# Fused attention and mixture-of-experts block, one core: expert 1's inputs also assembled from an early table read plus one-hot products

## The diff under test

Expert 1 gets what expert 0 has. The early read takes the rows of experts 0 and 1 (384 rows in place of 192). VectorE normalises expert 1's early rows after `choose_expert(7)`, and makes one-hot matrices for both experts; the second set lies in the buffer `G`. TensorE adds expert 1's parts in PSUM bank B3: `far_inputs(1)` and `near_inputs(6, 1)` stand where four `warm` products were, `near_inputs(7, 1)` between `hidden(0)` and `outputs(0)`. The transpose of expert 1's rows between `outputs(0)` and `hidden(1)` is gone. The reads of the whole table are in the order 0, 1, 2, ... in place of 1, 0, 2, ...

```diff
-            sp.dma_start(far, table[0:SLOTS]....).then_inc(sem["far_in"], 16)
+            sp.dma_start(far, table[0:EARLY * SLOTS]....).then_inc(sem["far_in"], 16)
...
-            for e in (1, 0, *range(2, E)):
+            for e in range(E):
                 sp.dma_start(er[:, e], rows_of).then_inc(sem["rows_in"][e], 16)
...
# TensorE
                 output_projection(7)
-                far_inputs()
+                far_inputs(0)
                 turn_h1(7)
                 warm(1)
                 logits(7)
-                near_inputs(6)
+                near_inputs(6, 0)
                 ranks(7)
-                warm(4)
-                near_inputs(7)
+                far_inputs(1)
+                near_inputs(6, 1)
+                near_inputs(7, 0)
                 warm(1)
...
+            def far_inputs(e):
+                pe.wait_ge(sem["xe_rows"], e + 1)
                 for t, (at, n) in enumerate(HALVES):
                     for k in range(KD):
+                        mm(ps[:, early_bank(e), k * CAP + at:k * CAP + at + n], xe[0:n, e, t, k * P:(k + 1) * P],
                            cst[0:n, ident_at:ident_at + n], t == 0 and k == 0, False)
+            def near_inputs(b, e):
+                i = b + NEAR - B
+                pe.wait_ge(sem["near_oh"], EARLY * i + e + 1)
+                pe.wait_ge(sem["near_xf"], i + 1)
                 for t, n in enumerate((R, N - R)):
                     for k in range(KD):
+                        x = mm(ps[:, early_bank(e), k * CAP:(k + 1) * CAP], xn2[0:n, i, t, k * P:(k + 1) * P],
+                               hot[e][0:n, i, t, :], False, b == B - 1 and t == 1 and k == KD - 1)
...
             drain()
             hidden(0)
+            near_inputs(B - 1, 1)
             outputs(0)
-            turn_inputs(1)
             hidden(1)
# VectorE
                 if b >= B - NEAR:
+                    for e in range(EARLY):
+                        for t in range(2):
+                            x = nc.vector.tensor_scalar(hot[e][:, b + NEAR - B, t, :], const("iota"), rsm[:, 3, t:t + 1],
+                                                        float(-e * SLOTS), ALU.subtract, ALU.is_equal)
+                        x.then_inc(sem["near_oh"], 1)
...
                 scale_output(7)
-                far_rows()
+                far_rows(0)
                 residual(7)
                 shift2(7)
                 choose_expert(7)
+                far_rows(1)
                 probability(7)
                 choose_slot(7)
...
             drain()
-            expert_inputs(1)
             dve.wait_ge(sem["rows_in"][0], 16)
             expert_targets(0)
```

More of the change, by code:

```diff
@@ L39 @@
 NEAR = 2
+EARLY = 2
 CUT = 66
@@ L142, in program @@
             "r (n t d) -> r n t d", n=YB, t=2)
-        far = flat(Dx[:, :, :])[0:TS, 0:2 * COLS].rearrange("r (t c) -> r t c", t=2)
-        hot = flat(qsg[:, :, :])[0:R, 0:NEAR * 2 * CAP].rearrange("r (n t c) -> r n t c", n=NEAR, t=2)
+        far = flat(Dx[:, :, :])[0:TS, 0:EARLY * 2 * COLS].rearrange("r (n t c) -> r n t c", n=EARLY, t=2)
+        hot = [flat(x[:, :, :])[0:R, 0:NEAR * 2 * CAP].rearrange("r (n t c) -> r n t c", n=NEAR, t=2) for x in (qsg, G)]
         ix = sb("ix", [TS, E, 2], U32)
@@ L206, in _ @@
             sp.wait_ge(sem["eDx"], B)
-            sp.dma_start(far, table[0:SLOTS].rearrange("(t r) d -> r t d", t=2)).then_inc(sem["far_in"], 16)
+            sp.dma_start(far, table[0:EARLY * SLOTS].rearrange("(n t r) d -> r n t d", n=EARLY, t=2)).then_inc(sem["far_in"], 16)
             store_h1(B - 1)
@@ L625, in turn_inputs, with early_bank @@
                 x.then_inc(sem["xeT_ps"], 1)
-            def far_inputs():
-                pe.wait_ge(sem["xe_rows"], 1)
+            def early_bank(e):
+                return B3 if e else B0
+            def far_inputs(e):
+                pe.wait_ge(sem["xe_rows"], e + 1)
                 for t, (at, n) in enumerate(HALVES):
                     for k in range(KD):
-                        mm(psB[:, 0, k * CAP + at:k * CAP + at + n], xe[0:n, 0, t, k * P:(k + 1) * P],
+                        mm(ps[:, early_bank(e), k * CAP + at:k * CAP + at + n], xe[0:n, e, t, k * P:(k + 1) * P],
                            cst[0:n, ident_at:ident_at + n], t == 0 and k == 0, False)
-            def near_inputs(b):
-                pe.wait_ge(sem["near_oh"], b + NEAR - B + 1)
-                pe.wait_ge(sem["near_xf"], b + NEAR - B + 1)
+            def near_inputs(b, e):
+                i = b + NEAR - B
+                pe.wait_ge(sem["near_oh"], EARLY * i + e + 1)
+                pe.wait_ge(sem["near_xf"], i + 1)
                 for t, n in enumerate((R, N - R)):
                     for k in range(KD):
-                        x = mm(psB[:, 0, k * CAP:(k + 1) * CAP], xn2[0:n, b + NEAR - B, t, k * P:(k + 1) * P],
-                               hot[0:n, b + NEAR - B, t, :], False, b == B - 1 and t == 1 and k == KD - 1)
+                        x = mm(ps[:, early_bank(e), k * CAP:(k + 1) * CAP], xn2[0:n, i, t, k * P:(k + 1) * P],
+                               hot[e][0:n, i, t, :], False, b == B - 1 and t == 1 and k == KD - 1)
                 if b == B - 1:
@@ L951, in keep_inputs @@
             def keep_inputs(e):
-                keep(e, flat(xeT[:, :, :]), psB[:, 0, 0:KD * CAP], sem["xeT_ps"], sem["xeT"])
+                keep(e, flat(xeT[:, :, :]), ps[:, B3 if e == 1 else B0, 0:KD * CAP], sem["xeT_ps"], sem["xeT"])
             def keep_outputs(e):
@@ L1345, in normalise, with far_rows @@
                 x.then_inc(sem["xe_rows"], 1)
-            def far_rows():
+            def far_rows(e):
                 dve.wait_ge(sem["far_in"], 16)
                 dve.wait_ge(sem["QET_ps"], 2 * B)
-                normalise(0, far)
+                normalise(e, far[:, e])
             def expert_inputs(e):
```

## What the kernel has to compute

```python
h = _L0_tok_ref(x, W, b); h = concatenate([h, txt], 1)
h = h + attn(layernorm(h))
h = h + ffn(layernorm(h))

def ffn(x):                        # 8 experts, 256 -> 1024 -> 256, cap = 8*177/8 = 177
    probs = softmax(xf @ Wr); eidx = argmax(probs); p_tok = probs[eidx]
    rank = position of the token among those of its expert, in token order
    keep = rank < cap              # later tokens of a full expert are dropped
    xe = xf[dispatch]              # (E, cap, 256)
    ye = maximum(xe @ W1, 0) @ W2
    y[dispatch] += ye * (p_tok * valid)
```

## Where the time went without the edit

| | |
|---|---|
| median of 3 runs | 336.34 us (335.83 to 336.63) |
| the profiled execution's own time | 333.81 us |
| its span in the trace | 331.5 us |
| granted TensorE clock, mean of the span | 0.973 |
| PE busy | 293.5 us (89%) |
| VectorE busy | 182.1 us (55%) |
| ScalarE busy | 147.6 us (45%) |
| GpSimd busy | 128.4 us (39%) |

### One profiled run, no edit

How to read it: one execution, slowest core, us unless ns; L and a number is a source line. 1 busy time by engine, 2 the same in 40 slices (tenths; PEclk the granted TensorE clock), 3 DMA queues, 4 the chain that set the end, 5 groups by cost and what they waited for, 6 DMA issues and landing times.

```text
span 331.5 us, 7320 instructions
## 1 busy us (share of the span) xinstructions
PE 293.5 (89%) x3024; PEld 260.1 (78%) x3024; DVE 182.1 (55%) x433; ACT 147.6 (45%) x282; POOL 128.4 (39%) x100
## 2 busy tenths in 40 slices
PE   4984888998899999999999799798978999999990
PEld 2674787877788788788878598586878999999990
DVE  2523586796897997987987956885203011101111
ACT  1158286565665756755665633133213222332210
POOL 6006354272574673863762560233700222112222
PEclk9998799999999999999999989799999999999997
DMA  7999600000001001011010010021229856650001
GB/s 232 266 336 424 285 4 2 2 5 19 2 6 41 5 11 39 2 19 32 0 32 19 20 17 15 1 45 38 38 68 316 350 170 257 217 190 21 22 12 31
DMA packets 17706, 29.90 MB, mean 90 GB/s; under 512 B 7449, under 2 KB 13702, under 8 KB 15626
## 3 DMA queue, kind: packets, MB, share of 16 engines
q1 hardware_dynamic: 9858, 25.21, 22.9%
q0 software_dynamic: 7040, 2.92, 4.1%
q10 hardware_dynamic: 776, 1.30, 1.2%
HBM read 23.46 MB, written 5.98 MB: 89 GB/s over the span
## 4 chain that ended last, share of the span: by engine, by line
PE 51%; DVE 14%; DMA 9%; issue 8%; ACT 7%; POOL 6%; SPq 3%; POOLq 1%; DVEq 0%; ACTq 0%
PE ps L231 45%; DMA table<-rows,slot 5%; ACT qsg L706 4%; DVE uT L977 3%; DMA wrs<-in_wr 3%; POOL table L1437 2%; PE ps L327 2%; DVE PAs L1070 1%; SPq L184 1%; PE ps L264 1%; ACT nl L706 1%; DVE st L1091 1%; PE ps L672 1%; POOL sT L1395 1%; PE ps L366 1%
## 5 line engine op out<-in xcount | busy, mean ns | idle before, releaser
L1437 POOL DMA_INDIRECT table<-rows,slot x16 | 33.4, 2087 | 31.4 <-issue 28.0
L1494 POOL DMA_INDIRECT out<-eDx,ix x16 | 15.4, 965 | 73.9 <-DVE ix L1358 59.4
L1365 DVE SCALAR_TENSOR_TENSOR eDx<-ps,PAs 96x256 f32<-96x256 f32 (+1 forms) x16 | 7.0, 475 | 63.6 <-PE ps L672 63.6
L231 PE MATMUL ps<-gab,w1s 128*128 128x177 f32 x256 | 40.0, 314 | 0.8 <-issue 0.6
L231 PE MATMUL ps<-ST,w2s 128*128 128x177 f32 x256 | 40.1, 313 | 0.0
L231 PEld LDWEIGHTS ps<-gab,w1s 128*128 128x128 f32 x256 | 38.8, 190 | 1.3 <-issue 1.3
L1395 POOL TENSOR_TENSOR sT<-cst,sf 128x712 f32<-128x712 f32 x8 | 16.4, 2048 | 58.7 <-ACT sf L706 58.7
L231 PEld LDWEIGHTS ps<-ST,w2s 128*128 128x128 f32 x256 | 38.6, 189 | 0.0
L231 PEld LDWEIGHTS ps<-QET,ST 64*89 64x89 f32 (+1 forms) x640 | 24.4, 148 | 8.6 <-DVE PAs L1070 4.4
L231 PE MATMUL ps<-QET,ST 64*66 64x66 f32 (+2 forms) x640 | 26.9, 231 | 4.5 <-DVE PAs L1070 3.2
L977 DVE TENSOR_TENSOR PAs<-ps,maskP 89x1068 f32<-89x1068 f32 x16 | 20.3, 1267 | 10.7 <-PE ps L231 10.2
(11 more groups left out here) (140 smaller groups left out, 625.0 us busy)
## 6 DMA issues: line engine op xcount, KB each, us to landing
w1s<-in_w SPq DMA_DIRECT2D x8, 1024.0 KB, 6.7
w2s<-in_w SPq DMA_DIRECT2D x8, 1024.0 KB, 7.0
table<-zero SPq DMA_DIRECT2D x1, 1560.0 KB, 13.0
PAs<-table SPq DMA_DIRECT2D x8, 195.0 KB, 4.0
w2s<-in_patches ACTq DMA_DIRECT2D x2, 441.0 KB, 8.5
w1s<-in_tok_w SPq DMA_DIRECT2D x2, 384.0 KB, 3.9
out<-rows SPq DMA_DIRECT2D x8, 89.0 KB
out<-rows SPq DMA_DIRECT2D x8, 88.0 KB
```

What stands on the lines that cost most here:

```text
L231: return nc.tensor.matmul(o, lhsT, rhs, start=start, stop=stop)
L1365: x = nc.vector.scalar_tensor_tensor(out=yo[0:n, e % YB, t, :], in0=psB[0:n, 2, t * D:(t + 1) * D], scalar=er[0:n, e, t, C_PROB:C_PROB + 1 ...
L1437: nc.gpsimd.indirect_dma_start(out=table, out_offset=bass.IndirectOffsetOnAxis(ap=slot[:, par, t:t + 1], axis=0), in_=rows[:, par, t, :], ...
L1494: nc.gpsimd.indirect_dma_start(out=out_rows, out_offset=bass.IndirectOffsetOnAxis(ap=ix[0:n, e, t:t + 1], axis=0), in_=yo[0:n, e % YB, t, ...
```

## Expected

From about 236.6 us on the kernel was taken as bound by TensorE except for one hole: 4.0 us gained, less 1.0, 0.8 and 1.3, gives 0.9 us faster, 335.4 us, range 334.6 to 336.7.

## Measured

The edit cost 0.7% of the run time.

| | before | after |
|---|---|---|
| median of 31 runs | 336.7 us (334.77 to 340.31) | 339.91 us (337.48 to 343.93) |
| ratio, 95% interval | | 1.007 (1.0048 to 1.0092) |
| the profiled execution's own time | 333.81 us | 340.66 us |
| its span | 331.5 us | 338.4 us |
| mean granted TensorE clock of the span | 0.973 | 0.947 |

The ratio compares undisturbed executions only; the medians count all. The kernel became slower by 0.7%, about 2.4 us, where 0.9 us faster had been forecast. Single executions of either kernel spread over several microseconds, so one profile against another shows where time went, and only the ratios show how much.

A forecast was written before the change was run, and what follows sets the result against it.

The forecast's parts named there:

- The hole of 4.0 us between the experts goes, one-hot products of 1.3 us come in there.: Between experts 0 and 1: the 4.0 us hole goes, transpose included; near_inputs(7, 1) before outputs(0) costs 1.3 us.
- The wait does not come back at expert 2.: At expert 2: rows normalised by about 252.5 us, TensorE asks for them at about 254.6, so no wait.
- The doubled read lands 1.0 us later.: Early read, 195 to 390 KB: lands in 3.4 us instead of 2.4, delaying router, one-hots and hidden(0) about 1.0.
- The additions after ranks(7) cost 0.8 us.: After ranks(7): turning and a one-hot product replace four idle-filling products, VectorE's extra 0.73 us delays them; 0.8 us later.
- The sum, 0.9 us faster.: Whole path to expert 1: 4.0 us gained, less 1.0, 0.8 and 1.3, gives 0.9 us faster.
- The path to the slower side: Early read lands 2 us later, VectorE's 0.73 us counts fully: 4.8 us against 4.0, 337.1 us; chance of slower 0.10.
- The rival, that the added work as such outweighs the hole: Ahead of hidden(0): two added products and VectorE's normalising, 1.74 us, outweigh the 4.0 us; from the experiments, no chance given.

## Review

### Why the prediction was wrong

The main cause of the slower time is TensorE's granted clock. The change made TensorE wait longer for the early read, ahead of the turning of expert 0's rows (0.67 us in the profile of before, 1.44 after). It also took out the four dense idle-filling products behind ranks(7), so that TensorE there has expert 1's lighter products and, at full clock, a second wait, of 1.18 us, for VectorE to normalise expert 1's rows. The engine then went into the one-hot products and into hidden(0) at 1.2 GHz. In the changed kernel's profile it stayed there for 13.6 us.

The measurement that shows it filled both waits and undid nothing of the change: three idle-filling products ahead of the turning of expert 0's early rows, and three between ranks(7) and the turning of expert 1's. From the turning of expert 1's early rows to expert 1's first product went 19.96 us in the changed kernel (237.48 to 257.44), against 15.09 (237.10 to 252.19) for the same instructions with both waits filled, where the clock was 1.00: turning 2.00 against 1.07, one-hot products 2.65 and 2.57 against 1.41 and 1.37, hidden(0) 6.65 against 5.06. The ratio to the kernel before went from 1.007 (1.0048 to 1.0092) to 0.9939 (0.9892 to 0.9987), some 4.4 us, and the mean clock of the executions from 0.951 to 0.970 in the middle.

Point by point:

- **The hole of 4.0 us between the experts goes, one-hot products of 1.3 us come in there.** Right. From hidden(0) to hidden(1) were 13.90 us before (236.62 to 250.52) and 10.92 (241.27 to 252.19) in the changed kernel with both waits filled: 2.98 gained, 4.0 less 1.3 being 2.7.
- **The wait does not come back at expert 2.** Right: its rows were normalised by 255.91 us, before expert 1's first product at 257.44; with both waits filled they were ready at 255.94 and wanted at 257.44.
- **The doubled read lands 1.0 us later.** Right in size: from its issue to the use of its rows were 2.40 us before, 3.14 after, and 3.43 in the kernel with both waits filled.
- **The additions after ranks(7) cost 0.8 us.** Too small by half. From the early rows' turning to hidden(0) were 8.28 us before (228.34 to 236.62) and 10.00 (231.27 to 241.27) with both waits filled, 1.72 more at full clock. The missing microsecond fits VectorE's normalising of expert 1's rows: in the changed kernel two operations of 1.42 and 0.39 us in place of two of 0.40, for which TensorE stood idle for 1.18 us in the profile with only the first wait filled. The longer one began while GpSimd was busy with a dispatch (234.95 to 236.99) and ended 0.1 us behind it; with the second wait filled alone, where the pair fell between two dispatches, it took 0.73, and with expert 1's work moved behind hidden(0), where it began 0.22 us ahead of one, 0.72. The Trainium skill, "SBUF — State Buffer", section "SBUF: two separate sides", says that a VectorE operation in a two-port mode and a GpSimd operation share one pair of ports as an exclusive lock: whichever starts first has it for the whole instruction, and the other waits. The trace agrees for the pair that began behind GpSimd, but no run took GpSimd's work away to show it.
- **The sum, 0.9 us faster.** The step that failed was to add durations of full clock for products whose surroundings the change rewrote; the clock was a term put at nothing without a reason, and in the changed kernel's profile it was 4.87 us (19.96 less 15.09). By the corrected terms there was nearly nothing to win: 2.98 less 1.72 less 1.0 is 0.2 to 0.3, and from the read's issue to expert 1's first product the profile with both waits filled says 25.13 us, that of before 25.37. On top of that the change brought the fall of the clock. The four idle-filling products were counted as an idle time to be used, when they also helped to hold the clock: with three such products back in that place, and nothing ahead of the turning of expert 0's rows, the ratio was 1.001 and the clock was whole again ahead of hidden(0). That is one profile; no run took them out alone and saw the clock fall there.
- **The path to the slower side** was named as a late read and VectorE's extra time in full, 337.1 us. VectorE's part did happen and a read 2 us later did not; neither is what made the measured 2.4 us.

The rival, that the added work as such outweighs the hole, falls with two runs: with all of that work in place and the waits filled the kernel was faster than the changed one by 1.3% and no slower than the one before, and with expert 1's parts moved behind hidden(0), and the four idle-filling products back, it stayed at 1.0066 (1.0024 to 1.0108). In the profile of the latter the clock was at half for 6.8 us, behind a wait of 1.82 us for the doubled read.

Which wait weighs more was not separated. The doubled read alone, in the kernel before, gave 1.0018 (0.9978 to 1.0058), so the longer first wait is unlikely to be the whole cause. With the first alone filled the ratio was 1.0034 (0.9985 to 1.0083) and the clock fell in the second; with the second alone filled it was 1.001 (0.9968 to 1.0051) and the clock fell after the first; only with both filled did it hold in the profile. With the early read split in two, expert 0's rows first, the ratio was 1.0033 (0.9994 to 1.0072), with a wait of 1.20 us left and the clock at half for 13.7 us.

Open is why the kernel with both waits filled gains 0.6% when its own stretch is only 0.2 us shorter than in the one profile of before. The mean clocks (0.970 against 0.961 in the middle, and 0.973 in that one profile) say that other executions of before lost more clock. Two variants of it show places where that can be. With the doubled read alone the clock was at half for 6.8 us from 232 on, which cost 3.07 us. With light products in place of the four dense ones it fell in the hole itself, at the end of a wait of 3.08 us, and hidden(1) took 7.46 us in place of 5.05; the change takes that hole away. That either happens in the kernel before itself was not seen. Nor is the 0.6% itself firm: counting all executions, the means are 336.8 and 337.3 us.

### What to carry to other kernels

Products that only keep TensorE busy are part of the schedule: when a change puts real work in their place, see what the new order leaves as waits and refill those, above all just before a long dense stretch, which then starts at half speed. Price such a change at both clock levels (one fall of 6.8 us cost 3.07 us here), not only at the one that the profile of before happens to show, and look at the mean clock of all executions beside their times. An operation that goes onto VectorE beside GpSimd's indirect DMAs is to be priced with the possibility that it waits for one (1.42 us in place of 0.40 here).

### What the runs showed of the hardware that was not expected

- Short waits were enough to go with a fall: the changed kernel's clock fell 2.8 us behind a wait of 1.44 us, and with the first wait filled alone inside one of 1.18 us. The length of the wait alone does not decide: the clock held behind one of 0.97 us with both waits filled, and behind the one of 2.89 us between experts 0 and 1 in the profile of before (1.00 from 246 to 253 us), while it fell at the end of one of 3.08 us in the kernel before with light products. The Trainium skill, "TensorE: Matmul & The Clock Gate", section "HAM oscillation — how this bites in real kernels", tells of waits for DMA between bursts of products, longer than most of those here, after which each burst starts at the low clock. The pattern here is the same in kind, with shorter waits.
- Once low, the clock stayed low over turnings and one-hot products that kept PE 6.00 of 6 us busy (237 to 243 us with the first wait filled, clock 0.50). Where idle-filling products of 128 partitions and 256 columns stood after ranks(7), it was back ahead of hidden(0), after 6.8 us twice and 10.2 once; where they did not, and the clock fell, it came back only inside hidden(0), after 10.2 to 13.7 us. That it is the kind of product that matters was not shown: the run meant for it did not fall.
